# Splitting the third stage's queries inside the second stage, pair by pair

### What does this kernel compute?

```python
x = x + L0_xattn(layernorm(x), ctx)      # stage a
x = x + L0_ffn(layernorm(x))             # stage b: causal, over 8 steps, 16 heads
x = x + L1_xattn(layernorm(x), ctx, ctx) # stage c
x = x + L1_ffn(layernorm(x))             # stage d: router, 64 experts, top 4, and shared experts

def L1_xattn(q, k, v, gamma):            # the stage whose queries are meant
    qh = q.reshape(B, 8, 16, 256); kh, vh = the same of k and v
    qk = einsum('bhdq,bhdl->bhql', qh, kh) / 4
    return gamma * einsum('bhql,bhdl->bhdq', softmax(qk), vh).reshape(B, 128, 256)
```

### Which lines change?

Batches are split in three groups: 0 and 1, 2 and 3, 4 to 7. For each, ScalarE writes the normalised rows in bf16 (the first part) and in float32; TensorE adds the float32 rows (through the identity) and the parts so far (through a negated identity) into a PSUM bank, which leaves the rest; ScalarE copies the bank as the next part. Groups 0 and 1 do this in stage b, the last group at the head of stage c. Each group is stored by one transfer, and the reload does the reordering. Values are turned in stage b, with ScalarE copying them. In stage a the first pair is normalised before the moments of the other three. Buffers are placed anew to make room (`QS` and `VO` lie under early buffers), the vector of ones is loaded from a 256-element source, and the maxima are stored part-major.

```diff
+class Queries:
+    GROUPS = ((0, 2), (2, 4), (4, NB))
+    ...
+    def moments(q, nc, link, stats, lo, hi):
+        for b in range(lo, hi):
+            last = nc.vector.bn_aggr(q.mv[:, b, :], stats[:, b, :])
+        link(last)
+        return nc.vector.tensor_scalar(q.vare[:, lo:hi], q.mv[:, lo:hi, 1], EPS, None, ALU.add)
+    def shifts(q, nc, lo, hi):
+        return nc.vector.scalar_tensor_tensor(q.shift[:, lo:hi], q.mv[:, lo:hi, 0], -1.0, q.rstd[:, lo:hi], ALU.mult, ALU.mult)
+    def normed(q, nc, X, xn, g):
+        lo, hi = q.GROUPS[g]
+        for b in range(lo, hi):
+            nc.scalar.activation(q.parts[g][:, 0, b - lo, :], X[:, b, :], ACT.Identity, bias=q.shift[:, b:b + 1], scale=q.rstd[:, b:b + 1])
+        for b in range(lo, hi):
+            last = nc.scalar.activation(xn[:, b, :], X[:, b, :], ACT.Identity, bias=q.shift[:, b:b + 1], scale=q.rstd[:, b:b + 1])
+        return last
+    def next_part(q, nc, bank, g, j):
+        lo, hi = q.GROUPS[g]
+        return nc.scalar.copy(q.parts[g][:, j, :, :], bank.rearrange("p (b t) -> p b t", t=T))
+    def rest(q, nc, bank, xn, ident, g, n):
+        lo, hi = q.GROUPS[g]
+        for b in range(lo, hi, 2):
+            half = bank[:, (b - lo) * T:(b - lo + 2) * T]
+            nc.tensor.matmul(half, ident[:, :], xn[:, b:b + 2, :].rearrange("p b t -> p (b t)"), start=True, stop=False)
+            for j in range(n):
+                last = nc.tensor.matmul(half, q.minus[:, :], q.parts[g][:, j, b - lo:b - lo + 2, :].rearrange("p b t -> p (b t)"), start=False, stop=(j == n - 1))
+        return last
+    def move(q, eng, g):
+        eng.wait_ge(q.s_act, 3 * g + 3)
+        eng.dma_start(q.qd[g], q.parts[g]).then_inc(q.s_qd, 16)
+        eng.wait_ge(q.s_qd, 16 * (g + 1))
+        if g:
+            eng.wait_ge(q.s_qin, 16 * 6 * g)
+        for j, part in enumerate(QPART):
+            eng.dma_start(q.QS[g][16 * j:16 * (j + 1), :, :, :].rearrange("d h b t -> d h (b t)"), q.qd[g][:, part, :, :].rearrange("(h d) b t -> d h (b t)", h=8)).then_inc(q.s_qin, 16)
 # stage a, VectorE: the moments' loop comes after xnorm's definition
             for j, (lo, hi) in enumerate(((0, 2), (2, NB))):
+                if j:
+                    xnorm(0)
                 dve.wait_ge(sx[j], 16)
                 ...
-            xnorm(0)
             for i in range(NP):
 # stage b, SyncE after the zeroing transfers
+            queries.move(sp, 0)
 # stage b, ScalarE
             for l in range(4, L):
                 take_projections(l)
+            for i in range(NG):
+                act.wait_ge(s_vt, i + 1)
+                nc.scalar.copy(VO[:, 2 * i:2 * i + 2, :, :, 0:16]..., PX[i % 2][:, :]...).then_inc(s_vz, 1)
             for g, (lo, hi) in enumerate(NORMED):
                 ...
                 nc.scalar.activation(std[:, lo:hi, :], ve[:, lo:hi, :], ACT.Sqrt).then_inc(s_std, 1)
+                if g:
+                    next_query_part(g - 1, 1)
                 for j, l in enumerate(range(lo, hi)):
                     ...
                     nc.scalar.copy(oT[:, i % 2, 0:T], PX[i % 2][:, 0:T]).then_inc(s_ots, 1)
+                if g:
+                    next_query_part(g - 1, 2)
+                if g < 2:
+                    first_query_part(g)
 # stage b, VectorE (attend = choice_weights, then products)
             residual(0)
             residual(1)
-            attend(6)
+            query_moments(0, 2).then_inc(shared.s_mv, 1)
+            choice_weights(6)
+            query_shifts(0)
+            products(6)
             residual(2)
             residual(3)
+            query_moments(2, 4).then_inc(shared.s_mv, 1)
             head_norm(1)
             scale(1)
-            attend(7)
+            choice_weights(7)
+            query_shifts(1)
+            products(7)
             residual(4)
             residual(5)
             head_norm(2)
             scale(2)
             residual(6)
             residual(7)
+            query_moments(4, 8).then_inc(shared.s_mv, 1)
 # stage b, TensorE
             project(7)
+            for i in range(NG):
+                for j in range(2):
+                    for c in range(2):
+                        last = nc.tensor.transpose(PX[i % 2][:, (2 * j + c) * P:(2 * j + c + 1) * P], C[:, 2 * i + j, c * P:(c + 1) * P], ident[:, :])
+                last.then_inc(s_vt, 1)
             ...
             sum_values(6)
+            first_rest(0)
             transpose_gated(4)
             transpose_gated(5)
+            second_rest(0)
             project_out(4)
             project_out(5)
             sum_values(7)
+            first_rest(1)
             transpose_gated(6)
             transpose_gated(7)
+            second_rest(1)
             project_out(6)
             project_out(7)
 # stage c, SyncE
-            parts_of_q(sp, 0)
+            queries.move(sp, 1)
             for b in range(NB):
                 sp.wait_ge(s_ms, 3 * b + 3)
                 ...
+                if b == 0:
+                    queries.move(sp, 2)
                 sp.wait_ge(s_min, 16 * (b + 1))
 # stage c, ScalarE
-            parts_of_q(act, 1)
+            sources_left(act)
+            act.wait_ge(queries.s_shift, 3)
+            queries.normed(nc, X, xn, 2).then_inc(queries.s_act, 1)
             first_part_of_max(0)
+            for j in (1, 2):
+                act.wait_ge(queries.s_pe, 4 + j)
+                queries.next_part(nc, PE2[0][:, :], 2, j).then_inc(queries.s_act, 1)
 # stage c, VectorE: moments, normalisation, split and the copies of the values are gone
+            queries.shifts(nc, *queries.GROUPS[2]).then_inc(queries.s_shift, 1)
 # stage c, TensorE: the turning of the values is gone
             for h in range(H):
                 scores(0, h)
             max_rows(0)
+            pe.wait_ge(queries.s_act, 7)
+            queries.rest(nc, PE2[0], xn, ident, 2, 1).then_inc(queries.s_pe, 1)
             for h in range(H):
                 scores(1, h)
+                if h == 3:
+                    pe.wait_ge(queries.s_act, 8)
+                    queries.rest(nc, PE2[0], xn, ident, 2, 2).then_inc(queries.s_pe, 1)
+            pe.wait_ge(queries.s_act, 9)
             for b in range(NB + 1):
```

More of the change, by code:

```diff
@@ L273, in take_projections, with __init__, rows @@
         nc.scalar.copy(f.KV[:, l, :], kv[:, 0:384]).then_inc(f.s_kv, 1)
+class Queries:
+    GROUPS = ((0, 2), (2, 4), (4, NB))
+    def __init__(q, sb, sem, route):
+        q.mv = sb("c_mv", [P, NB, 2])
+        q.vare = sb("c_vare", [P, NB])
+        q.rstd = sb("c_rstd", [P, NB])
+        q.shift = sb("c_shift", [P, NB])
+        q.minus = route.mask[:, 0:2, :].rearrange("p b e -> p (b e)")
+        q.s_shift, q.s_act, q.s_pe = sem("c_shift"), sem("c_parts"), sem("c_rests")
+        q.s_qd, q.s_qin = sem("c_q_stored"), sem("c_q_loaded")
+    def moments(q, nc, link, stats, lo, hi):
[31 more added lines that the diff above has]
+            eng.dma_start(q.QS[g][16 * j:16 * (j + 1), :, :, :].rearrange("d h b t -> d h (b t)"), q.qd[g][:, part, :, :].rearrange("(h d) b t -> d h (b t)", h=8)).then_inc(q.s_qin, 16)
+    def rows(q, n, b, h):
+        g = min(b // 2, 2)
+        return q.QS[g][0:n, h, b - q.GROUPS[g][0], :]
@@ L321, in stage_a @@
         xa = sb("xa", [P, 2, T])
-        ksp, kr = shared.ksp, sb("kr", [P, 2, T])
+        ksp, kr = shared.ksp, early[:, 3328:3840].rearrange("p (b t) -> p b t", b=2)
+        queries = shared.queries
         PS = shared.PS
@@ L424, in rstd_of_pair @@
                 pool.tensor_tensor(front.rstd[:, 2 * g:2 * g + 2], front.vare[:, 2 * g:2 * g + 2], half[:, 0:2], ALU.pow).then_inc(s_rstd, 1)
+            pool.tensor_scalar(queries.minus[:, :], ident[:, :], -1.0, None, ALU.mult).then_inc(s_id, 1)
             for i in range(NP - 1):
@@ L539, in link @@
                 dve.wait_ge(s_dv, n[0])
[L541 to L549, removed]
             def xnorm(i):
@@ L559, in xnorm @@
                 last.then_inc(s_xn, 1)
+            for j, (lo, hi) in enumerate(((0, 2), (2, NB))):
+                if j:
+                    xnorm(0)
+                dve.wait_ge(sx[j], 16)
+                for b in range(lo, hi):
+                    last = nc.vector.bn_stats(stats[:, b, :], X[:, b, :])
+                link(last)
+                for b in range(lo, hi):
+                    last = nc.vector.bn_aggr(mv[:, b, :], stats[:, b, :])
+                link(last)
+                nc.vector.tensor_scalar(vare[:, lo:hi], mv[:, lo:hi, 1], EPS, None, ALU.add).then_inc(s_mv, 1)
             def take_g(i):
@@ L835, in stage_b @@
         r2 = route.lb[:, :, :].rearrange("p (a b) e -> p a (b e)", b=2)
-        r1k = sb("b_r1k", [P, 4, P])
-        r2k = sb("b_r2k", [P, 4, P])
-        QR = sb("b_QR", [P, L, P])
+        r1k, r2k = (shared.QSF[:, 512 * j:512 * j + 512].rearrange("p (l n) -> p l n", l=4) for j in range(2))
+        QR = shared.QSF[:, 7168:8192].rearrange("p (l n) -> p l n", l=L)
         KR = sb("b_KR", [P, L, P])
@@ L848, in stage_b @@
```

(89 more changed lines are left out.)

53 lines of the change are left out of this document (25 added, 28 removed).

### What does the profiler show before the change?

One profiled execution on the slowest core, in us unless ns is written; L12 is line 12 of the kernel. 1 busy time (PEld: TensorE's weight loads), 2 busy tenths in 40 slices (PEclk: granted clock), 3 DMA queues, 4 the chain that ended last, 5 costly groups with the idle time before them and its releaser, 6 DMA issues. The chain is left out here.

```text
span 437.4 us, 6368 instructions
## 1 busy us (share of the span) xinstructions
PE 311.4 (71%) x2204; PEld 202.3 (46%) x2204; DVE 268.5 (61%) x586; ACT 131.8 (30%) x270; POOL 128.0 (29%) x173
## 2 busy tenths in 40 slices
PE   1857758738478531542999887897589989969885
PEld 0535434424357420111655554355567767746344
DVE  3885645387999759550787756859037543546145
ACT  1323225345401100011666554220064443323010
POOL 1854323330300052010212110177750005710472
PEclk9999857979959965555899899899599998979699
DMA  7300799489996004994236000792999965993333
GB/s 248 113 0 1 122 130 144 56 289 342 343 343 223 0 0 73 180 126 58 100 118 227 4 4 2 300 380 95 356 387 343 367 229 180 349 315 139 119 107 96
DMA packets 59733, 76.62 MB, mean 175 GB/s; under 512 B 5243, under 2 KB 55163, under 8 KB 57875
## 3 DMA queue, kind: packets, MB, share of 16 engines
q1 hardware_dynamic: 44227, 54.32, 42.2%
q10 hardware_dynamic: 12080, 12.42, 11.7%
q0 software_dynamic: 3392, 9.44, 6.4%
HBM read 41.37 MB, written 34.70 MB: 174 GB/s over the span
## 5 line engine op out<-in xcount | busy, mean ns | idle before, releaser
L1352 DVE TENSOR_REDUCE c_nm<-pm 128x2 f32<-128x512 f32 x64 | 41.1, 684 | 28.1 <-PE pm L1420 27.5
L1317 ACT ACTIVATE c_pT<-c_pe 128x1024 f32<-128x1024 f32 x32 | 32.8, 1024 | 38.6 <-PE c_pe L1439 38.6
L1670 POOL DMA_INDIRECT expert_rows_in<-XN,d_slots x32 | 31.9, 997 | 15.8 <-issue 15.8
L1439 PE MATMUL c_pe<-c_QS,KS 99*128 99x256 bf16 x128 | 21.6, 296 | 14.9 <-DMA c_QS<-max_parts 14.8
L1420 PE MATMUL pm<-KS,c_QS 96*128 96x256 bf16 x128 | 27.0, 326 | 5.6 <-DMA c_QS<-q_parts 3.4
L1958 PE MATMUL pm<-ident,d_xg 128*128 128x128 f32 x144 | 22.0, 301 | 9.7 <-DMA d_xg<-expert_rows_in 9.7
L1108 PE MATMUL po<-WGU,ident 128*128 128x256 f32 x72 | 19.8, 435 | 9.4 <-DVE WGU L1036 8.0
L1847 DVE TENSOR_TENSOR d_sgs<-d_pgu,d_sgs 128x256 f32<-128x256 f32 x18 | 7.6, 424 | 29.1 <-ACT d_sgs L1725 29.1
L1278 POOL TENSOR_TENSOR c_nmr<-c_nmT,c_nms 16x128 f32<-16x128 f32 x8 | 3.3, 417 | 72.2 <-ACT c_nmT L1307 72.2
L1966 PE MATMUL d_pgu<-d_WGU,d_xgT 128*64 128x128 f32 x384 | 24.3, 281 | 0.2 <-issue 0.2
L1958 PEld LDWEIGHTS pm<-ident,d_xg 128*128 128x128 f32 x144 | 17.4, 154 | 13.4 <-DMA d_xg<-expert_rows_in 10.7
(11 more groups left out here) (286 smaller groups left out, 690.4 us busy)
## 6 DMA issues: line engine op xcount, KB each, us to landing
expert_rows_in<-b_zeros SPq DMA_DIRECT2D x6, 2048.0 KB, 16.3
d_xg<-expert_rows_in SPq DMA_DIRECT2D x18, 512.0 KB, 7.6
expert_rows_out<-d_hs ACTq DMA_DIRECT2D x16, 512.0 KB, 7.5
d_WGU<-w_gu_dram SPq DMA_DIRECT2D x3, 2048.0 KB, 7.3
expert_rows_out<-b_zeros SPq DMA_DIRECT2D x2, 2048.0 KB, 18.1
KS<-k_parts SPq DMA_DIRECT2D x6, 512.0 KB
d_WD<-w_down_turned_dram SPq DMA_DIRECT2D x3, 1024.0 KB, 9.3
c_QS<-q_parts ACTq DMA_DIRECT2D x6, 384.0 KB, 12.8
```

Of the source, the lines that this page charges most:

```text
L1317: nc.scalar.activation(pT[:, b % 2, u // 2, 4 * (u % 2):4 * (u % 2) + 4, :], PE2[u % 2][:, :].rearrange("p (h q) -> p h q", h=4), ACT.Exp, ...
L1352: nc.vector.tensor_reduce(nm[:, b % 2, h, :], PM[h % 2][:, :].rearrange("p (c l) -> p c l", c=NC), X_AXIS, ALU.max, negate=True).then_inc( ...
L1439: last = nc.tensor.matmul(PE2[u % 2][:, k * T:(k + 1) * T], KS[0:ROWS + 3, b, h0 + k, c * P:(c + 1) * P], QS[0:ROWS + 3, b, h0 + k, :], st ...
L1670: pool.indirect_dma_start(out=XG[hh][:, :], out_offset=bass.IndirectOffsetOnAxis(ap=slots[:, hh, i:i + 1], axis=0), in_=XN[:, HB * hh + i ...
```

### How fast was the old version?

| | |
|---|---|
| time, median of 3 runs | 439.18 us (436.51 to 439.66) |
| profiled execution: its own time, its span | 439.07 us, 437.4 us |
| busy over the span | PE 311.4, DVE 268.5, ACT 131.8, POOL 128.0 us |
| granted TensorE clock, 164 to 206 us | 0.50 |
| granted TensorE clock, 206 to 260 us | 0.92 |
| PE busy, 164 to 206 us | 13.6 of 42 us |

### What did the forecast say?

The prediction took a line of transfers, not an engine, to bound the kernel. Third stage near 159, first transposed scores about 178, store 3, load 13 and maxima 4 put batch 1 near 198, 14.5 us sooner: 424 us, between 414 and 432.

### What happened to the run time?

New time over old: 0.9695, so faster.

The changed kernel took 424.48 us (median of 4 runs, 422.51 to 426.44) beside 437.85 us (4 runs, 435.9 to 439.66) for the kernel before on the same chip: a ratio of 0.9695 (95% interval 0.9626 to 0.9765). Later, on another chip, it took 425.1 us beside 440.35 us, a ratio of 0.9608 (0.9529 to 0.9686). The gain is about 13 us in the first pair of medians and 15 us in the second.

The account below looks back on a forecast made before the run.

Parts of the forecast that it names:

- two rounds of scores of 6 us and 8 us of rests: Head of the third stage: scores of about 6 us each round, some 8 us of rests; first transposed scores at about 178.
- a line of transfers: Where the change acts: transfers, not an engine, bind the kernel; the last group's load had kept the maxima's store waiting 14 us.
- The first stage's new order: First stage: normalising the first pair before the second load's moments, not after them at 11.30 us, saves perhaps 1.5 us.
- The second stage, put at 3 us longer: Second stage: moments, shifts and rests between its own matmuls add 3 us, so the third stage begins near 159.
- The load of the last group: Third stage: last group stored in 3 us, then 1.57 MB instead of 2.36 MB loaded in 13 us, batch 1's maxima behind it.
- Everything later moves with it: After batch 1: its transposed scores begin near 198 instead of 212.45, 14.5 us sooner, and everything later moves equally.

### Why was the prediction right, and where its terms were off?

The main cause of the measured gain is that the queries of the first pair (batches 0 and 1) are split, stored and reloaded before the third stage begins. With that pair's split and transfers put back to the head of the stage, and everything else of the change kept, the kernel took 446.14 us, beside 425.1 us for the changed kernel and 440.35 us for the kernel before. So with this way of splitting, the pair's early work is worth 21 us; without it the kernel is 5.8 us slower than before (3 to 10 us by the interval). In its trace the whole head moves: the first scores come 18.4 us later than in the changed kernel, the last group's load 18.4 us (198.53 after 180.13) and batch 1 18.9 us. With the pair's transfers alone put back the kernel took 435.72 us, beside 440.71 us for the kernel before, and its first scores and its batch 1 both came 9 us later; so the early transfers are worth about 9 us in the trace (11 in the medians), and the early split about as much again (batch 1 at 216.25 us with both late, at 206.73 with the transfers alone). What the other parts give, each by itself, no run isolates: the values turned in the second stage, VectorE's work moved to ScalarE and TensorE, and a smaller last group.

The prediction said 424 us, from one sum: the transposed scores of batch 1 would begin near 198 us instead of 212.45, and all that follows would move with them. They began at 197.37, and the kernel took 424.48. The mechanism held; that both figures are hit within 1 us is in part luck, because the terms err both ways. From the second stage's end at 159 us, two rounds of scores of 6 us and 8 us of rests make 179, not the 178 that was written. The third stage began 1.4 us later than forecast, and from there to the last group's store it took 3.2 us less than the 19 us of the forecast; the store took 0.9 us more, the load 1.9 us more, and the way from the reload of the maxima to batch 1 took 1.6 us less. The forecast gain of 15 us stands beside 13.4 and 15.3 us in the two pairs of medians. Its terms, one by one:

- **What bounds the stage.** The prediction called it a line of transfers, with the maxima of one batch standing behind the last group's load. That is shown: when only half of that load was put in front, the maxima waited 6.6 us instead of 12 and batch 1 began at 190.57 instead of 197.37. The Trainium skill, "DMA: Bandwidth & Descriptors", section "Issuing engines are not separate DMA queues", says that transfers issued by different engines run on the same 16 DMA engines. The traces are in line with it: before the change the load was issued by ScalarE and the maxima by SyncE, and the maxima still waited 14 us; after it both were SyncE's, and they waited 12.
- **Where the early scores went.** The scores of batch 0 begin 19.9 us sooner, but the gain at batch 1 is 15.1 us. The last group sets that: its parts are stored only at 176.23 us, where VectorE had finished them at 172.9 before, since on TensorE its rests stand behind the first scores and each further part needs another pass over ScalarE. Its load is issued 3.3 us sooner all the same, because its store takes 3.9 us and not 10.5; before, eight stores of 144 KB, while the first pair's own reload was under way, stood between the parts and the load:

```profile
171.13 1.76 DVE L1346 TENSOR_TENSOR WSH<-XT,WSH 128x1536 bf16<-128x1536 f32 x1
172.14 3.25 SPq L1240 DMA_DIRECT2D c_QS<-q_parts  x6
172.92 7.76 ACTq L1237 DMA_DIRECT2D q_parts<-WSH  x8
...
183.38 2.71 ACTq L1240 DMA_DIRECT2D c_QS<-q_parts  x6
```

  Another 4.3 us come from the shorter time between the load's issue and the reload that it holds up (14.9 us instead of 19.2), and 7.5 us from batch 0's being already in front of it. The prediction had this order, with batch 0 at 178 us (176.99 measured).
- **The first stage's new order, put at 1.5 us.** This step failed. It gives its lead at the second pair (14.67 and 15.83 us in two traces, 17.11 with the old order), but with the old order put back the second stage's first residual came at 131.27 us, beside 131.22 and 131.83, and the third stage's first scores at 159.84, beside 159.80 and 160.41. The kernel took 425.56 us, which the times alone could not tell from a loss of 1.5 us. The changed kernel does lead the kernel before at that residual (133.31), but not by this; where the lead comes from was not settled.
- **The second stage, put at 3 us longer.** It lost 2.8 us between its first residual (131.83, 1.5 us ahead of 133.31) and the end of its last row statistics (158.21, 1.3 us behind 156.93). The lead of 1.5 us is used up in small steps by the last scaling (151.17 after 151.11); the rest is lost at the end of the stage. The timeline of the kernel before, and then of the changed one:

```profile
151.11 0.69 DVE L1052 TENSOR_TENSOR XN<-d_small,b_vr 128x512 f32<-128x512 f32 x1
...
154.40 0.42 DVE L1059 TENSOR_TENSOR X<-ps,X 128x256 f32<-128x256 f32 x1 [2.60 <-PE ps L1146]
```

```profile
151.17 0.69 DVE L1143 TENSOR_TENSOR XN<-d_small,b_vr 128x512 f32<-128x512 f32 x1
...
152.41 1.59 PE L315 MATMUL po<-XN,ident 128*128 128x512 f32 x2
153.80 1.06 PE L317 MATMUL po<-d_oh,d_mask 128*128 128x512 bf16 x2
154.65 2.63 PE L1267 MATMUL ps<-b_wo,b_xn 128*128 128x256 f32 x8
...
156.53 0.42 DVE L1150 TENSOR_TENSOR X<-ps,X 128x256 f32<-128x256 f32 x1 [4.66 <-PE ps L1267]
```

  The second pair's last rest (L315, L317) takes 2.2 us of TensorE ahead of the last output projections (L1267), and the residual that needs them waits 4.66 us instead of 2.60; 0.9 us of that comes back by the last statistics. That this is its price was read from the traces and not tried. The third stage's first scores then began at 160.41 us, not 159. GpSimd's power of the last four batches (158.90 to 159.91 us) now lies in the second stage, and the third begins behind it; this too was read from the trace.
- **The load of the last group, put at 13 us, and 3 us for its store.** The store took 3.9 us to the load's issue. From there to the reload of the maxima it was 14.9 us: 2.9 us to issue the six loads and the maxima's store behind them, and 12 us until that store was done. With the last group's store split in eight it took 5.5 us, so one store is worth about 2 us there, too little for the times to resolve.
- **"Everything later moves with it."** Nearly: 15.1 us at batch 1, 13.9 us at the first expert weights, 12.4 us at the end of the span. The part lost up to the expert weights goes with the clock. Batch 1 now starts after 15 us of idle time with the lower clock level granted (0.50): the four matmuls of its first quarter take 1.03 us, and the next quarter starts 3.56 us later; before, the clock was up when batch 1 came, four took 0.61 us and the next quarter started 2.14 us later, with this line:

```profile
214.59 0.61 PE L1439 MATMUL c_pe<-c_QS,KS 99*128 99x256 bf16 x4
```

  From batch 1 to the expert weights it took 62.6 us before at a granted clock of 0.97 in the mean, and 63.8 and 65.6 us in two traces of the changed kernel at 0.95 and 0.92. That the clock is the cause was not tried, and the last 1.5 us were not followed.

### What carries over to other kernels?

Before work is moved out of a stage's head, look for the transfer that the next small one stands behind, and ask which batch will meet it after the change: here the first scores came 20 us sooner, but batch 1, which stands behind the last group's load, only 15. A large load that is not needed yet held up the small transfer issued behind it by 12 to 14 us, from its own queue and from another; issue it in pieces between the small ones, and see where the pieces meet the next. With half of it moved behind the next maxima the kernel took 421.11 us, beside 424.48 and 425.1. Splitting work across ScalarE and TensorE took it off VectorE, but put it behind TensorE's own order: the part that matters is the one whose result is transferred last.

### What had not been expected

The loads of the query parts run at about a third of the rate of the zeroing stores, in both kernels, while the DMA engines count as nearly full. Each load writes 16 partitions. The changed kernel's load of 1.57 MB moved 111 GB/s at a DMA share of 0.89; the kernel before moved 124 GB/s at a share of 1.00 in its larger load (183.4 to 202.5 us), in longer pieces; the zeroing stores from all 128 partitions move 343 GB/s at full share (98 to 114 us). The Trainium skill, "SBUF — State Buffer", section "Door 1: The DMA port swizzle", says that the rate depends on how many of 16 ports the partitions reach, and gives 104 GB/s for partitions 0 to 15, which reach four. The loads here agree with that figure within 20%; no run here changed the partitions, and the zeroing stores go the other way, to HBM, so that this is the reason is not shown.

Eight smaller stores of the last group cost about 2 us and not 4: eight stores of 96 KB were done 5.5 us after the first was issued, one of 768 KB after 3.4 to 3.9.
